# Basis pieces of 128 rows in one block, one-hots tile by tile in the last layer, and the edge MLP's bias product in the array's other rows

## What was changed

1. The basis pieces get 128 rows (8 of zeros at the end; the attention rows and the small quarter matrix are filled up in the same way), and the host lays them out so that each piece is one contiguous block in HBM. A piece then has 1024 KB in place of 960 KB.
2. In the edge MLP the bias rows, the ones and the zeros move to partitions 64 to 127 (64 rows, all but three of the bias rows zero). The bias product of tile t-1 is issued after the first attribute product of tile t, whose operands are in partitions 0 to 63; only the last tile's is issued in `message`.
3. In the last layer VectorE makes one one-hot after each pair sum, in place of four before every fourth one. The rings have 8, 16 and 6 places in place of 6, 12 and 4.

```diff
-QROWS = 120
+QROWS = P
...
-                    sp.dma_start(ring1[0:QROWS, j % RING1, :], a["basis1_rows"][:, j, :]).then_inc(sem(f"basis1_in{j % RING1}"), 16)
+                    sp.dma_start(ring1[0:QROWS, j % RING1, :], a["basis1_rows"][j]).then_inc(sem(f"basis1_in{j % RING1}"), 16)
...
-                    sp.dma_start(ring1[0:QROWS, j % 2, :], a["basis2_rows"][:, j, :]).then_inc(sem(f"basis2_in{j % 2}"), 16)
+                    sp.dma_start(ring1[0:QROWS, j % 2, :], a["basis2_rows"][j]).then_inc(sem(f"basis2_in{j % 2}"), 16)
...
-            b2_rows = sb("b2_rows", [3, D], BF16, p3)
-            ones = sb("ones", [3, P], BF16, p3)
+            b2_rows = sb("b2_rows", [P, D], BF16, p3)[ED:P, :]
+            ones = sb("ones", [P, P], BF16, p3)[ED:P, :]
...
                     for k in range(KT):
                         m = nc.tensor.matmul(PS[:, pre_bank(t), k * P:(k + 1) * P], w_attr[:, k * P:(k + 1) * P],
                                              attr[:, t * P:(t + 1) * P], start=False, stop=True, skip_group_check=True)
+                        if k == 0 and t:
+                            bias(t - 1)
                     m.then_inc(sem("pre_mm"), 1)
 
+                def bias(t):
+                    pe.wait_ge(sem("mish0"), t + 1)
+                    nc.tensor.matmul(PS[:, mes_bank(t), :], ones, b2_rows, start=True, stop=False, skip_group_check=True)
+
                 def message(t):
-                    pe.wait_ge(sem("mish0"), t + 1)
+                    if t == NS - 1:
+                        bias(t)
                     o = PS[:, mes_bank(t), :]
-                    nc.tensor.matmul(o, ones[:], b2_rows[:], start=True, stop=False)
...
-            GOT5, HOT5, PAIR5, TURN_GROUP = 6, 12, 4, 4
+            GOT5, HOT5, PAIR5, TURN_GROUP = 8, 16, 6, 4
...
-                one_hots(0)
-                one_hots(1)
+                for t in range(2 * TURN_GROUP):
+                    one_hot(t)
                 for t in range(NS):
-                    if t % TURN_GROUP == 0 and t // TURN_GROUP + 2 < N_TURN:
-                        one_hots(t // TURN_GROUP + 2)
                     add_pair(t)
+                    if t + 2 * TURN_GROUP < SC:
+                        one_hot(t + 2 * TURN_GROUP)
...
-    return np.ascontiguousarray(basis.reshape(b, 4, 4, i // 16, o).transpose(0, 1, 3, 2, 4)).reshape(b * 4, i // 16, 4 * o)
+    rows = np.zeros((i // 16, QROWS, 4 * o), basis.dtype)
+    rows[:, :4 * b] = basis.reshape(b, 4, 4, i // 16, o).transpose(3, 0, 1, 2, 4).reshape(i // 16, 4 * b, 4 * o)
+    return rows
```

More of the change, by code:

```diff
@@ L40 @@
 LOW = 2
-assert ET == 3 * SUB and SUB * P < PACK and (PACK + 1) * SUB * P < 2**24 and QROWS == NB * 4
+assert ET == 3 * SUB and SUB * P < PACK and (PACK + 1) * SUB * P < 2**24 and NB * 4 <= QROWS
 TAIL = NP - 512
@@ L971, in gnn_stack @@
             is_dst3 = sb("is_dst3", [P, 2, P], F32, p3)
-            none = sb("none", [3, P], BF16, p3)
+            none = sb("none", [P, P], BF16, p3)[ED:P, :]
             idx = rec[:, :, 0:2].bitcast(I32)
@@ L990, in _ @@
                 sp.wait_ge(sem("b2_split"), 6)
+                sp.wait_ge(sem("b2_zero"), 1)
                 for j in range(3):
@@ L1016, in _ @@
             def _(dve):
-                nc.vector.memset(ones[:], 1.0).then_inc(sem("b2_ones"), 1)
-                nc.vector.memset(none[:], 0.0).then_inc(sem("none"), 1)
+                nc.vector.memset(b2_rows, 0.0).then_inc(sem("b2_zero"), 1)
+                nc.vector.memset(ones, 1.0).then_inc(sem("b2_ones"), 1)
+                nc.vector.memset(none, 0.0).then_inc(sem("none"), 1)
                 dve.wait_ge(sem("b2_in"), 16)
@@ L1134, in pre @@
                                              attr[:, t * P:(t + 1) * P], start=False, stop=True, skip_group_check=True)
+                        if k == 0 and t:
+                            bias(t - 1)
                     m.then_inc(sem("pre_mm"), 1)
+                def bias(t):
+                    pe.wait_ge(sem("mish0"), t + 1)
+                    nc.tensor.matmul(PS[:, mes_bank(t), :], ones, b2_rows, start=True, stop=False, skip_group_check=True)
                 def message(t):
-                    pe.wait_ge(sem("mish0"), t + 1)
+                    if t == NS - 1:
+                        bias(t)
                     o = PS[:, mes_bank(t), :]
-                    nc.tensor.matmul(o, ones[:], b2_rows[:], start=True, stop=False)
                     for k in range(KT):
                         m = nc.tensor.matmul(o, hidT[:, t % 2, k * P:(k + 1) * P], w2[:, k, :], start=False,
-                                             stop=(k == KT - 1))
+                                             stop=(k == KT - 1), skip_group_check=True)
                     m.then_inc(sem("mes_mm"), 1)
@@ L1167, in _ @@
                 pe.wait_ge(sem("b2_rows"), 48)
+                pe.wait_ge(sem("b2_ones"), 1)
                 for c in range(NT):
-                    nc.tensor.matmul(PS[:, c, :], none[:], b2_rows[:], start=True, stop=False, skip_group_check=True)
+                    nc.tensor.matmul(PS[:, c, :], none, b2_rows, start=True, stop=False, skip_group_check=True)
                 for s in range(-1, NS + 2):
@@ L1173, in _ @@
                         pe.wait_ge(sem("w2_scaled"), 1)
-                        pe.wait_ge(sem("b2_ones"), 1)
                     if 0 <= s - 1 < NS:
@@ L1340, in _, with one_hot @@
             def _(dve):
[L1341 to L1347, removed]
+                def one_hot(t):
+                    if t >= HOT5:
+                        dve.wait_ge(sem("sum_mm5"), t - HOT5 + 1)
+                    nc.vector.tensor_scalar(is_src5[:, t % HOT5, :], slot_of_col[:], rec5[:, t, 1:2], None,
+                                            ALU.is_equal).then_inc(sem("is_src5"), 1)
                 def add_pair(t):
@@ L1438, in by_rows, with pad_rows @@
     b, i, o = basis.shape
-    return np.ascontiguousarray(basis.reshape(b, 4, 4, i // 16, o).transpose(0, 1, 3, 2, 4)).reshape(b * 4, i // 16, 4 * o)
+    rows = np.zeros((i // 16, QROWS, 4 * o), basis.dtype)
+    rows[:, :4 * b] = basis.reshape(b, 4, 4, i // 16, o).transpose(3, 0, 1, 2, 4).reshape(i // 16, 4 * b, 4 * o)
+    return rows
+def pad_rows(v):
+    return np.concatenate([v, np.zeros((QROWS - len(v),) + v.shape[1:], v.dtype)])
 def lay_out(inputs):
@@ L1464, in lay_out @@
         "in_ident": np.eye(P, dtype=f32),
-        "in_quarter": np.tile(np.eye(4, dtype=f32), (NB, 1)),
-        "att1_rows": np.ascontiguousarray(np.repeat(g["L0_gnn_att1"].T, 4, axis=0)),
-        "att2_rows": np.ascontiguousarray(np.repeat(g["L0_gnn_att2"].T, 4, axis=0)),
+        "in_quarter": pad_rows(np.tile(np.eye(4, dtype=f32), (NB, 1))),
+        "att1_rows": pad_rows(np.repeat(g["L0_gnn_att1"].T, 4, axis=0)),
+        "att2_rows": pad_rows(np.repeat(g["L0_gnn_att2"].T, 4, axis=0)),
         "basis1_rows": by_rows(g["L0_gnn_basis1"]),
```

## What the kernel has to compute

```python
# layer 0: relational layer, two times, with weights mixed from 30 bases
w = einsum('rb,bio->rio', att, basis)            # basis is (30, 512, 512)
msg = where(edge_type == 0, gate0 * x_j @ w[0], gate1 * x_j @ w[1])
out = segment_sum(msg, row) + x @ root + bias
# layer 1: GCN with a dense layer behind it
# layer 2: edge MLP
edge_feat = concat([x[src], x[dst], edge_attr])  # edge_attr has 64 columns
h = mish(edge_feat @ W1 + b1)
messages = mish(h @ W2 + b2)
agg = segment_sum(messages, dst)
# layer 3: edge layer
m_ij = relu(concat([x[src], x[tgt]]) @ W.T + b)
out = segment_sum(m_ij, src)
```

## The kernel as it stood

| what | value |
|---|---|
| median of 3 runs (lowest to highest) | 1554.41 us (1547.38 to 1555.59) |
| the profiled execution: its own time, its span | 1555.13 us, 1553.3 us |
| TensorE busy over the span | 1319.3 us, 85% |
| mean granted TensorE clock | 0.927 |
| 0 to 300 us: TensorE busy, DMA share, mean rate | 225.31 us, 0.69, 185 GB/s |
| 300 to 405 us: the same | 72.87 us, 0.80, 196 GB/s |
| 335 to 400 us alone: DMA rate | 234 GB/s |
| 700 to 1250 us (edge MLP): TensorE, VectorE, ScalarE busy, granted clock | 540.95, 359.04, 305.00 us, 0.99 |
| 1350 to 1553 us (last layer): the same | 154.37, 89.33, 63.46 us, 0.94 |
| last layer, one-hot of one tile on VectorE | 354 ns |
| last layer, pair sum of one tile on VectorE | 688 ns |

### One profiled run, no edit

The page is one execution under the profiler, slowest core; times in us unless marked ns, Lnnn a source line. Parts: engine busy times, 40 slices in busy tenths (PEclk is TensorE's granted clock), DMA queues, the critical chain, the costliest instruction groups (busy, mean ns, idle before and its releaser), DMA issues. The chain is left out here.

```text
span 1553.3 us, 15025 instructions
## 1 busy us (share of the span) xinstructions
PE 1319.3 (85%) x4913; PEld 664.5 (43%) x4913; DVE 779.5 (50%) x1515; ACT 495.9 (32%) x855; POOL 451.6 (29%) x469
## 2 busy tenths in 40 slices
PE   6387689966589999699999999999999774878884
PEld 2132254422244444455555555555555451434442
DVE  4074265554502313256666666666666345235553
ACT  0011021100110111345555555555555320124342
POOL 1057007277370000323332222233220000035551
PEclk9698889987789999889999999999999897889997
DMA  8969962079840000652222322222220100044443
GB/s 272 231 152 253 234 179 82 28 194 236 231 163 3 0 0 34 227 188 82 82 84 87 87 83 81 82 82 83 86 86 17 55 1 0 0 131 147 148 139 94
DMA packets 53591, 172.69 MB, mean 111 GB/s; under 512 B 12330, under 2 KB 12874, under 8 KB 46989
## 3 DMA queue, kind: packets, MB, share of 16 engines
q0 software_dynamic: 30960, 90.43, 19.6%
q1 hardware_dynamic: 22557, 81.30, 18.9%
HBM read 157.17 MB, written 14.52 MB: 111 GB/s over the span
## 5 line engine op out<-in xcount | busy, mean ns | idle before, releaser
L1142 PE MATMUL PS<-w,hidT 128*128 128x512 f32 x696 | 324.7, 610 | 0.0
L1007 POOL DMA_INDIRECT got_i<-table_i,rec x87 | 83.4, 959 | 508.8 <-DVE pair_sum L1033 331.5
L530 POOL DMA_INDIRECT rec_scratch<-rec_src,slot_row x168 | 180.5, 1074 | 132.7 <-DVE rec_src L601 81.8
L1142 PEld LDWEIGHTS PS<-w,hidT 128*128 128x128 f32 x696 | 126.3, 191 | 146.3 <-issue 146.3
L1098 ACT ACTIVATE grow<-grow,two 128x512 f32<-128x512 f32 x174 | 125.6, 722 | 170.9 <-DVE grow L1042 170.9
L1040 DVE TENSOR_SCALAR grow<-grow 128x512 f32<-128x512 f32 x174 | 76.6, 440 | 170.1 <-ACT grow L1093 170.1
L292 PE MATMUL PS<-ring,mixer 120*32 120x512 f32 x384 | 61.1, 716 | 100.5 <-DMA ring<-basis_rows 72.4
L262 PE MATMUL PS<-is_src,is_dst 128*128 128x512 bf16 x420 | 118.2, 415 | 11.5 <-DVE is_src L574 11.0
L1042 DVE SCALAR_TENSOR_TENSOR grow<-grow 128x512 f32<-128x512 f32 x174 | 120.6, 693 | 6.0
L1093 ACT ACTIVATE grow<-PS 128x512 f32<-128x512 f32 x174 | 102.1, 587 | 66.3 <-PE PS L1142 63.1
L843 ACT COPY stage<-PS 128x512 f32<-128x512 f32 x48 | 28.2, 588 | 296.0 <-PE PS L292 178.6
(11 more groups left out here) (200 smaller groups left out, 1670.2 us busy)
## 6 DMA issues: line engine op xcount, KB each, us to landing
ring<-basis_rows SPq DMA_DIRECT2D x48, 960.0 KB, 13.4
ring<-basis_low POOLq DMA_DIRECT2D x30, 512.0 KB, 10.5
w_scratch<-stage SPq DMA_DIRECT2D x96, 32.0 KB
rec_scratch<-ring POOLq DMA_DIRECT2D x2, 1496.0 KB, 17.1
rec<-rec_scratch SPq DMA_DIRECT2D x4, 748.0 KB, 11.3
rec_src<-edge_rec SPq DMA_DIRECT2D x2, 1428.0 KB, 22.3
rec_scratch<-rec_src,slot_row POOLq DMA_INDIRECT x168
rows_in<-in_rows_in SPq DMA_DIRECT2D x2, 1024.0 KB, 17.8
```

The source lines that it names most:

```text
L530: nc.gpsimd.indirect_dma_start(out=(rec5_dram, rec3_dram)[d], out_offset=bass.IndirectOffsetOnAxis(ap=slot_row[:, d, t:t + 1], axis=0), in ...
L1007: nc.gpsimd.indirect_dma_start(out=got[s][:, t % GOT3, :], out_offset=None, in_=tables[0][s], in_offset=bass.IndirectOffsetOnAxis(ap=idx[: ...
L1142: m = nc.tensor.matmul(o, hidT[:, t % 2, k * P:(k + 1) * P], w2[:, k, :], start=False, stop=(k == KT - 1))
```

## Expected

TensorE was taken to bound both edge stages, and to wait 72.4 us for basis pieces. From 1554 us, 17 (edge MLP), 20 (last layer) and 4 (bases) came off, giving 1513 us, range 1492 to 1539.

## Measured

Faster: a run takes 7.7% less time than it did.

The kernel after takes 1433.04 us (median of 4 runs, 1428.88 to 1437.44), the one before 1555.0 us beside it: a ratio of 0.9226, 95% interval 0.9186 to 0.9267. That is 122 us less, where 41 us less were forecast.

What follows compares the result with a forecast made beforehand.

Steps and rivals of the forecast that it cites:

- 4 us from the basis pieces: Loads of basis pieces: even split over engines and contiguous source, set against more bytes, taken as 4 us off, least certain.
- 17 from the edge MLP: Edge MLP: bias product overlapped with attribute products, 0.20 us a tile times 87 tiles, 17 us off.
- 20 from the last layer: Last layer: spreading out the one-hots removes most of TensorE's 22.3 us of waits, 20 us off.
- 7% more bytes: Basis pieces: larger pieces cost 4 us more, as 16 pieces times 64 KB at 234 GB/s.
- an even split over 16 engines: Basis pieces: 128 rows divide evenly over 16 DMA engines, which could give 1/16 of the loading time.
- The stretch from 335 to 400 us: Basis loading in the kernel before: DMA engines taken as full, so added bytes are priced at 234 GB/s.
- 16 pieces: Basis loading from 335 to 400 us: pieces charged 64 KB more each at 234 GB/s, 4 us in all.
- row halves of the array work side by side: Edge MLP: overlap assumed from column strips, saving part of the bias product's 0.32 us a tile; without it, 1530 us.
- the 0.12 us a tile: Edge MLP: allowance for one more weight load between attribute products, taken off the gain, leaving 0.20 us a tile.
- the hidden values are ready in time: Edge MLP: hidden values there over a microsecond before the first attribute product ends, so the earlier wait costs nothing.
- four one-hots of 0.35 us: Last layer: made by VectorE ahead of every fourth tile's pair sum, they make TensorE wait 1.17 us; spreading them out fits.
- The way to slower that was named: Whole kernel: no overlap of halves, 13 us for 48 larger pieces, little last-layer gain; near 1563 us; slower had chance 0.03.

## Review

### Why the prediction was wrong

The forecast was 1513 us, in a range of 1492 to 1539, and the direction was right; the measured 1433 us lie 59 us under the range. It was the sum of three gains: 4 us from the basis pieces, 17 from the edge MLP, 20 from the last layer. All three were too small, one by far.

**The bases, forecast at 4 us, measured at 67.** This is the step that failed. The forecast put 7% more bytes against an even split over 16 engines, "1/16 of the loading time", and netted the two; the waits of TensorE for evictions, 27.8 us, stood in no term. In the traces the first phase (counting edges and mixing bases) was 67 us shorter, and with 120-row pieces put back, in one block or with the rows 256 KB apart, the kernel took 1494 to 1503 us in place of 1433. The main cause of the measured outcome is the row count of the pieces, 128 in place of 120: putting 120 rows back loses 61 to 70 of the 122 us. The layout does not: 128 rows of a strided source, 1432.8 us, were as fast as 128 rows in one block, 1433.0 us. The forecast treated the effect as a lost share of engines. What the traces show is slower packets: a row of a piece, 8 KB, took a median 0.55 us with 120 rows in a block and 0.31 us with 128, and the hardware queue kept 16 engines for 292 us with 120 rows and for 229 us with 128, although 128 rows have more bytes. The stretch from 335 to 400 us, which the forecast used for the price of bytes, was not at a limit of bytes; its counterpart in the kernel after moved more bytes with a lower share. Both stretches, before and then after (us, busy time of TensorE, weight loads, VectorE, ScalarE and GpSimd, granted clock, DMA share, GB/s):

```profile
335.00:400.00 65.00, 41.87 (x144) 15.99 (x143) 26.61 (x23) 6.79 (x12) 45.57 (x50) 0.82 0.97 234
```

```profile
280.00:345.00 65.00, 50.45 (x159) 19.90 (x158) 29.10 (x25) 7.07 (x12) 48.66 (x53) 0.85 0.80 283
```

The forecast also charged 16 pieces to the first of these stretches, in which 9 were issued. Fewer and shorter waits of TensorE for pieces (72.4 to 43.9 us) and for the evictions behind them (27.8 to 5.5 us) make 51 us of the 67; beside that TensorE, which rested 37.9 us ahead of the root products in place of 74.7, was granted a clock of 0.94 in place of 0.89 there, and its busy time fell from 217.6 to 203.8 us for the same instructions.

Why a load of 120 rows has slower packets is shown in part. The counts of small packets say that it uses 15 engines, and that 112 rows use 16. The Trainium skill, "DMA: Bandwidth & Descriptors", section "Why a DMA increments its semaphore by 16 and not by 1", says that a load takes the largest number of engines up to 16 that divides the slowest dimension, here the rows, of both its source and its destination; by this 120 rows go to 15 and 112 to 16. The trace agrees, with 51 more small packets for 51 loads. But a kernel with 112-row pieces, which leaves out two bases, took 1455.9 us, and its 8 KB packets took a median 0.47 us, still half as long again as with 128 rows. So the sixteenth engine is at most a part of it. Nor do the other queues slow them: packets beside which no other queue moved anything took 0.56, 0.47 and 0.31 us with 120, 112 and 128 rows. The same page, section "The descriptor swizzle", says that in a load of 128 partitions each engine writes the partitions of one memory port of its own. Whether loads of 112 and 120 rows lose this, so that engines meet at the ports, is a guess: slower packets are what it would look like, but no run here shows which rows an engine takes, or separates this from other properties of a load with fewer than 128 rows. That stays open.

**The edge MLP, forecast at 17 us, measured at 26.** The mechanism was right: that row halves of the array work side by side was assumed, and with the bias rows moved back to the attributes' half, in the same place of the order, the stage took 16.8 us more. The other 9 us came with that place, behind the first attribute product. The Trainium skill, "TensorE: Matmul & The Clock Gate", section "Part 3: Packing small matmuls — row/col tiling", says that small matmuls in different tiles of the array, row groups among them, run at the same time, and the trace agrees for these: bias and attribute products start 0.01 us apart. The size was off by the 0.12 us a tile that were set aside for one more weight load; there was no such cost. From the first attribute product to the message it now takes 1.08 us in place of 1.41, and that the hidden values are ready in time held (one wait of 3.0 us in the whole stage).

**The last layer, forecast at 20 us, measured at 30.** The forecast said that four one-hots of 0.35 us ahead of a pair sum make it late, and that spreading them out cures it. The cause was another one. With the one-hots in fours again and the larger rings kept, the loop lost nothing: 122 us, as with one per tile, against 152 before. The one-hots had waited 42.8 us for TensorE to free places in their ring of 12. The last two of each group needed places whose segment sums TensorE had yet to do, so the pair sum behind them came late. The larger rings remove that wait. One one-hot per tile with the old rings wasn't tried; by the order in the code it would need a place that is long free, so the cure that was forecast may be enough as well, for another reason than the one given. The 22.3 us of waits for pair sums were also not the whole price. The rounds of four tiles shrank from 7.3 to 5.7 us, 1.17 us of it the wait and some 0.4 us around it, where the matmuls behind a wait follow each other less closely.

The way to slower that was named, near 1563 us (no overlap, 13 us for bytes, little gained in the last layer; 1554 and 13 are 1567, so 4 us of gain were left in it unsaid), failed in all its parts: the halves overlap, the larger pieces landed sooner, and the last layer gained 30 us.

### What to carry to other kernels

Give a load that matters all 128 partitions, padding with zeros if need be: here pieces with 7% more bytes landed in a median 7.9 us in place of 13.4. A DMA share near 1 need not be a limit of bytes (here 0.97 at 234 GB/s, and 0.80 at 283 GB/s in the corresponding stretch after); divide the bytes of a queue by its share of the engines' time and compare it between stretches and shapes before you price bytes by it. When a consumer waits for a producer that has little work, look at what the producer waited for: here VectorE was late because it waited for a free place in a full ring (42.8 us), not because of its burst of work.

### What the hardware showed that was not expected

Loads of 120, 112 and 128 rows of 8 KB ran at 278, 304 and 369 GB/s (queue 1's bytes over its share of 16 engines' time; all its loads are in this figure, the pieces being over half of the bytes), and a packet of one row took a median 0.55, 0.47 and 0.31 us. Other traffic gained a little as well: the software queue moved the same 90.43 MB in 304 to 307 us of 16 engines in the kernels with 120 rows (0.196 times 1553.3 before), and in 283 to 294 us in those with 128 (0.198 times 1431.9 after). The distance between rows in HBM, 256 KB, 264 KB or none, made no difference beyond the spread of the runs.

A bf16 matmul of 64 rows and 512 columns was hidden whole behind fp32 matmuls of 128 columns in the other 64 rows: the block of eight attribute products takes 1.08 us with it, and took 1.09 us without it (903.67 to 904.76 in the kernel before).
